# A fused mixture, state-space mixer and mixture kernel: a prologue staged by batch halves, the last mixture placed among the output shares, and a moved bank wait

### What does this kernel compute?

```python
x = x + 0.5 * ffn(layernorm(x))     # mixture: softmax router over 8 heads of rank 16
x = x + attn(layernorm(x))          # the mixer; itself residual + out
x = x + 0.5 * ffn(layernorm(x))     # the same mixture again

# ffn
scores = 8 * softmax(x @ Wr.T + br)
out = 2 * einsum('bshr,hor,bsh->bso', einsum('bsd,hrd->bshr', x, A), B, scores)

# attn
h = x * rsqrt(mean(x * x) + eps) * norm_w
gate, hBC, dt = split(h @ in_proj_w.T)              # 8192, 8192 + 2 * 1024, 128 columns
hid, B, C = split(silu(causal_conv(hBC, conv_w, conv_b)))
dt = softplus(dt + dt_bias)                         # 128 heads of 64, 8 groups of B and C
A_cs = cumsum(-exp(A_log) * dt)                     # within each of 4 chunks of 128 tokens
y = Y_diag + Y_off + D * hid                        # chunked scan: in the chunk, from the chunks before
y = rms_by_group(y * silu(gate)) * gnorm_w
out = x + y @ out_proj_w.T
```

### What was edited?

In the prologue, each stage of the first mixture and of the normed input is issued block by block in an interleaved order on each engine; x comes in four loads in place of two. The low products stay in PSUM. The factor of the mixer's RMS norm is worked out from the variance of the layer norm, in place of a squaring pass. The normed blocks are written by ScalarE (scale and shift) in place of VectorE. Projections, dt, running sums and their writes to DRAM go by batch halves, and the chunk decays are waited for later. In each group's tail the wait for bank X0 stands in front of the square sums instead of the first share. In the last group the share (1, 0) goes ahead of (0, 1), and the gate projection of the first half goes ahead of the chunk states. The second mixture is cut in steps for one block each, and a step is issued after each share of the last group.

```diff
-            sp.wait_ge(cs_ok, 1)
-            sp.dma_start(cs_d, dtS[4][:]).then_inc(scratch_out, 16)
-            sp.wait_ge(dt_act, 5)
+            for b in range(NB):
+                sp.wait_ge(cs_ok, b + 1)
+                sp.dma_start(cs_d[:, b * S:(b + 1) * S], dtS[4][:, b * S:(b + 1) * S]).then_inc(scratch_out, 16)
+            sp.wait_ge(scratch_out, 16 * NB)
+            sp.wait_ge(h_ok, NT)
+            cs_rows(0, 0)
+            cs_rows(0, 1)
+            sp.wait_ge(dt_act, 7)
             for b in range(NB):
                 for c in range(2):
...
+            pe.wait_ge(ident_ok, 1)
+            x_first(0)
+            x_first(1)
+            pe.wait_ge(ffw_in, FFW)
+            low_first(0)
+            for k in range(2, 6):
+                x_first(k)
+                low_first(k - 1)
+            scored_first(0)
+            x_first(6)
+            low_first(5)
+            ffn_first(0)
+            x_first(7)
+            low_first(6)
+            ffn_first(1)
+            low_first(7)
+            ffn_first(2)
+            ffn_first(3)
+            scored_first(1)
+            ffn_first(4)
+            ffn_first(5)
+            h_first(0)
+            ffn_first(6)
+            h_first(1)
+            h_first(2)
+            h_first(3)
+            ffn_first(7)
 
             def first(name, wt, b):
                 ready(pe, name)
                 i = ONCE[name]
                 project(bank(name), wt, b).then_inc(o_full[i[0]][i[1]], 1)
 
+            for k in range(NCH):
+                freed(pe, f"hT{k}")
             pe.wait_ge(wd_lo, 1)
+            first("dt0", WTd, 0)
+            pe.wait_ge(wth_lo, 1)
+            first("h0", WTh, 0)
             pe.wait_ge(wtb_lo, 1)
-            for b in range(NB):
-                for k in range(NCH * b, NCH * (b + 1)):
-                    freed(pe, f"hT{k}")
-                first(f"dt{b}", WTd, b)
-                first(f"bc0{b}", WTf[0], b)
+            first("bc00", WTf[0], 0)
+            h_first(4)
+            h_first(5)
             pe.wait_ge(wtb_lo, 2)
-            for b in range(NB):
-                first(f"bc1{b}", WTf[1], b)
-            pe.wait_ge(wth_lo, 1)
-            for b in range(NB):
-                first(f"h{b}", WTh, b)
-            for name, src, made, n in (("dttok", dtS[2], tok_ok, 1), ("cstok", dtS[4], cs_ok, 1),
-                                       ("dctok", dtS[5], dt_act, 4)):
-                pe.wait_ge(made, n)
+            first("bc10", WTf[1], 0)
+            h_first(6)
+            h_first(7)
+            for k in range(NCH, NT):
+                freed(pe, f"hT{k}")
+            first("dt1", WTd, 1)
+            first("bc01", WTf[0], 1)
+            first("bc11", WTf[1], 1)
+            first("h1", WTh, 1)
+            for name, src, made in (("dttok", dtS[2], tok_ok), ("cstok", dtS[4], cs_ok), ("dctok", dtS[5], dc_ok)):
                 for i in range(2):
+                    pe.wait_ge(made, i + 1)
                     transposes(f"{name}{i}", [src[:, (4 * i + c) * P:(4 * i + c + 1) * P] for c in range(4)])
             for i in range(2):
-                pe.wait_ge(bc_ok, 4)
+                pe.wait_ge(bc_ok, 2 * i + 2)
+                ready(pe, f"Bt{i}")
+                b_tok(bank(f"Bt{i}"), i).then_inc(o_full["X"][i], 1)
+            for i in range(2):
                 freed(pe, f"dctok{i}")
                 cb(psR[:, i], i).then_inc(cb_ok, 1)
-                ready(pe, f"Bt{i}")
-                b_tok(bank(f"Bt{i}"), i).then_inc(o_full["X"][i], 1)
-            for (b, i), n in before_loop.items():
-                pe.wait_ge(o_free[b][i], n)
             pe.wait_ge(const_ok, 1)
...
                     hid_next(1)
+                if last:
+                    gate(0)
                 chunk_states(0)
                 chunk_states(1)
-                gate(0)
+                if not last:
+                    gate(0)
                 gate(1)
                 for b in range(NB):
 
...
+            def mixture(step):
+
+                def at(lag):
+                    j, odd = divmod(step - lag, 2)
+                    return j if not odd and 0 <= j < NT else None
+
+                j = at(7)
+                if j is not None:
+                    freed(pe, f"lsT1{j}")
+                    if j == 0:
+                        pe.wait_ge(l_free["X"][0], 2 * (G - 1) + 1)
+                    ready(pe, f"ffn1{j}")
+                    pe.matmul(bank(f"ffn1{j}"), LST[:, j], BTm[:], start=True, stop=True).then_inc(o_full["X"][0], 1)
+                j = at(6)
+                if j is not None:
+                    pe.wait_ge(ls_ok, 3 + j)
+                    transposes(f"lsT1{j}", [LS[:, j]])
+                j = at(4)
+                if j is not None:
+                    if j == 0:
+                        pe.wait_ge(ffw_in, 2 * FFW)
+                    freed(pe, f"xT1{j}")
+                    ready(pe, f"low1{j}")
+                    low_product(1, j, bank(f"low1{j}")[:, 0:HR + FH]).then_inc(o_full["P"][j % 2], 1)
+                j = at(3)
+                if j is not None:
+                    pe.wait_ge(x3_ok, j + 1)
+                    transposes(f"xT1{j}", [MX[1].XH[:, j, a * P:(a + 1) * P] for a in range(KD)])
...
                             mm = pe.matmul(psD[:, m % 2], y, w[:, kt], start=(hf == 0 and n == 0),
                                            stop=(hf == 1 and n == 11))
                             n += 1
@@ -621,13 +698,14 @@
                 def squares():
 
                     pe.wait_ge(y_step, Y0 + 4 * TPG * (g + 1))
...
 
-                ended("X", 0)
                 share(0, 0)
                 if last:
+                    share(1, 0)
                     share(0, 1)
                     squares()
...
-                    share(m, 0)
+                    if not last or m > 1:
+                        share(m, 0)
+                    if last:
+                        mixture(2 * m)
                     share(m, 1)
+                    if last:
+                        mixture(2 * m + 1)
                 if not last:
...
-            pe.wait_ge(l_free["X"][0], 2 * (G - 1) + 1)
-            pe.wait_ge(l_free["D"][0], 4 * (G - 1) + 4)
-            pe.wait_ge(l_free["D"][1], 4 * (G - 1) + 4)
-            ffn(1)
+            for step in range(2 * NT, 2 * NT + 6):
+                mixture(step)
...
+            for k in range(4):
+                residual(k)
+            act.wait_ge(tab_in, 16 * 6)
+            act.activation(negA[:], negA[:], ACT.Exp).then_inc(a_exp, 1)
+            dt_exp(0)
+            mixer_normed(4)
+            mixer_normed(5)
+            h_turned(4)
+            mixer_normed(6)
+            h_turned(5)
+            mixer_normed(7)
+            hid_taps(0)
+            h_turned(6)
+            h_turned(7)
+            dt_log(0)
+            first_taps(0, 0)
+            first_taps(1, 0)
+            act.wait_ge(rawg_in, 16)
+            hi(raw_g, WTg, wtg_hi)
+            dt_exp(1)
+            dt_log(1)
+            first_taps(0, 1)
+            decay_to_end(0)
+            first_taps(1, 1)
+            hid_taps(1)
+            act.wait_ge(rawh_in, 32)
+            hi(raw_h, WTh, wth_hi)
+            decay_to_end(1)
+            act.activation(dtS[6][:, 0:NT], dtS[4][:, P - 1::P], ACT.Exp).then_inc(dt_act, 1)
...
+                if last:
+                    share_hi(g, 1, 0, last)
...
+                if last:
+                    for step in range(1, 2 * NT + 7):
+                        if step + 2 < 2 * NT:
+                            share_hi(g, (step + 2) // 2, step % 2, last)
+                        mixture(step)
+                    return
...
+            def mixer_argument(i):
+                h4 = slice(4 * i, 4 * i + 4)
+                for k in range(4 * i, 4 * i + 4):
+                    last = aggregated(k)
+                link(last)
+                dve.tensor_scalar(rv[:, 1, h4], bag[:, h4, 1], 1.0 + RMS_EPS, LN_EPS * RMS_EPS, ALU.mult, ALU.add)
+                argument(h4)
+
+            def mixer_shift(i):
+                h4 = slice(4 * i, 4 * i + 4)
+                dve.wait_ge(ln_fac, 5 + i)
+                ln_shift(slice(0, 2), h4)
+                dve.wait_ge(nb_ok, 5 + i)
+                dve.tensor_scalar(rs[:, 0, h4], rs[:, 0, h4], 1.0, None, ALU.add).then_inc(res_ok, 1)
+
+            def weighted(k):
+                dve.wait_ge(hn_ok, k + 1)
+                dve.tensor_tensor(HN[:, k], MX[0].XH[:, k], nwB[:], ALU.mult).then_inc(h_ok, 1)
...
+            logits_first(0)
+            scored_first(0)
+            added_first(0)
+            stats_first(0)
+            added_first(1)
+            stats_first(1)
+            logits_first(1)
+            added_first(2)
+            stats_first(2)
+            added_first(3)
+            link(stats_first(3))
+            mixer_argument(0)
+            scored_first(1)
+            mixer_shift(0)
...
             dt_biased(0)
+            mixer_shift(1)
+            weighted(4)
```

(202 more changed lines are left out.)

498 lines of the change are left out of this document (239 added, 259 removed).

### Where does the old version spend its time?

How to read it: one execution, slowest core, us unless ns; L and a number is a source line. 1 busy time by engine, 2 the same in 40 slices (tenths; PEclk the granted TensorE clock), 3 DMA queues, 4 the chain that set the end, 5 groups by cost and what they waited for, 6 DMA issues and landing times.

```text
span 1682.9 us, 35845 instructions
## 1 busy us (share of the span) xinstructions
PE 1611.8 (96%) x9728; PEld 1354.2 (80%) x9728; DVE 1225.8 (73%) x2301; ACT 1094.7 (65%) x2138; POOL 852.8 (51%) x557
## 2 busy tenths in 40 slices
PE   5779999999999999999999999999999999999998
PEld 3668888888788888888888887888888888888776
DVE  7668874788748885588747886488856887488855
ACT  2468862788538882588628884488726885388822
POOL 1317771377506763177614775067622775157810
PEclk9789999999999999999999999999999999999999
DMA  3043420344104440334204340143302442044301
GB/s 107 19 134 132 137 84 13 107 143 131 44 30 136 149 121 11 91 118 149 69 13 136 124 146 19 56 139 130 112 13 91 133 136 64 13 144 125 109 13 51
DMA packets 72536, 155.31 MB, mean 92 GB/s; under 512 B 9376, under 2 KB 25888, under 8 KB 72480
## 3 DMA queue, kind: packets, MB, share of 16 engines
q1 hardware_dynamic: 72480, 154.75, 29.4%
HBM read 152.09 MB, written 2.62 MB: 92 GB/s over the span
## 4 chain that ended last, share of the span: by engine, by line
PE 84%; DVE 8%; issue 3%; ACT 2%; DMA 1%; DVEq 0%; SPq 0%; POOL 0%; ACTq 0%; POOLq 0%
PE psP L441 44%; PE psD L607 18%; PE psD L577 6%; PE psX L584 5%; PE psX L554 4%; PE psX L533 3%; DVE scores L1137 1%; DVE C_T L1025 1%; DVE yg_split L1121 1%; DVE hidT L1025 1%; PE psX L625 1%; PE psD L481 1%; PE psR L449 1%; PE psP L471 1%; DMA chunk_decays<-chunk_decay 0%
## 5 line engine op out<-in xcount | busy, mean ns | idle before, releaser
L441 PE MATMUL psP<-hT_hi,wt_hid 128*128 128x512 f32 x1024 | 349.9, 403 | 2.1 <-DVE wt_hid L954 2.1
L607 PE MATMUL psD<-wo_hi,yg_split 128*128 128x512 f32 x1024 | 326.8, 394 | 19.2 <-DVE decay_in L1191 12.3
L441 PE MATMUL psP<-hT_hi,wt_gate 128*128 128x512 f32 x1024 | 333.4, 397 | 3.8 <-DVE hidT L1025 3.8
L812 ACT ACTIVATE scores<-scores,neg_cs_tok 128x128 f32<-128x128 f32 x1024 | 320.1, 393 | 0.8
L1025 DVE SCALAR_TENSOR_TENSOR hidT<-psP,conv_w,hidT 128x511 f32<-128x511 f32 (+2 forms) x384 | 287.3, 749 | 39.3 <-ACT hidT L671 15.8
L1320 POOL TENSOR_SCALAR_AFFINE_SELECT scores<-cs_rows 128x1024 f32<-128x1024 f32 x128 | 151.8, 1208 | 258.9 <-PE psD L577 208.5
L1342 POOL TENSOR_TENSOR hid_dt_decay<-hid_dt,decay_tok 128x384 f32<-128x384 f32 x128 | 104.5, 835 | 314.7 <-DVE hid_dt L1147 275.7
L788 ACT ACTIVATE yg_split<-yg 128x512 fp32r<-128x512 f32 x128 | 80.7, 631 | 269.7 <-PE psD L607 210.8
L607 PEld LDWEIGHTS psD<-wo_hi,yg_split 128*128 128x128 f32 x1024 | 193.6, 189 | 65.0 <-issue 17.0
L441 PEld LDWEIGHTS psP<-hT_hi,wt_gate 128*128 128x128 f32 x1024 | 193.9, 189 | 42.5 <-DVE hidT L1025 4.0
L441 PEld LDWEIGHTS psP<-hT_hi,wt_hid 128*128 128x128 f32 x1024 | 192.5, 188 | 40.4 <-issue 2.5
(11 more groups left out here) (156 smaller groups left out, 2790.0 us busy)
## 6 DMA issues: line engine op xcount, KB each, us to landing
cs_rows<-running_sums SPq DMA_DIRECT2D x128, 512.0 KB, 5.1
decay_rows<-running_sums SPq DMA_DIRECT2D x128, 192.0 KB, 3.3
raw_hid<-in_in_proj_t SPq DMA_DIRECT2D x66, 256.0 KB, 2.6
raw_gate<-in_in_proj_t SPq DMA_DIRECT2D x64, 256.0 KB, 5.5
wo_raw<-in_out_proj_t SPq DMA_DIRECT2D x64, 256.0 KB, 2.9
residual<-in_x SPq DMA_DIRECT2D x2, 1024.0 KB, 6.8
raw_b<-in_in_proj_t SPq DMA_DIRECT2D x8, 256.0 KB, 2.6
raw_c<-in_in_proj_t SPq DMA_DIRECT2D x8, 256.0 KB, 2.7
```

Source lines behind the costliest of these rows:

```text
L441: last = pe.matmul(dst, w, h[:, a, cols], start=(n == 0), stop=(n == 3 * KD - 1))
L607: mm = pe.matmul(psD[:, m % 2], y, w[:, kt], start=(hf == 0 and n == 0), stop=(hf == 1 and n == 11))
L812: last_i = act.activation(LM[:, h, b, c], LM[:, h, b, c], ACT.Exp, bias=nct[:, k, bass.ds(2 * t + h, 1)])
```

### How fast was the old version?

| | before |
|---|---|
| median of 3 runs | 1683.75 us |
| profiled execution's own time | 1685.03 us |
| its span | 1682.9 us |
| TensorE matmuls (PE), busy | 1611.8 us, 96% |
| VectorE (DVE), busy | 1225.8 us, 73% |
| ScalarE (ACT), busy | 1094.7 us, 65% |
| GpSimd (POOL), busy | 852.8 us, 51% |
| mean granted TensorE clock | 0.987 |
| HBM traffic | 154.7 MB, 92 GB/s |

### What was expected?

The prediction took TensorE (96% busy) to bound the loop over tiles, with gains only where it idles: 20 (prologue) + 10 (group tails) + 2 + 3 (end) = 35 us off 1683.75, about 1649 us, range 1637 to 1664 us.

### Did it help?

The edit saved 1.0% of the run time.

The changed kernel takes 1667.05 us (median of 4 runs, 1665.41 to 1668.39) against 1683.37 us before. The ratio is 0.9897, with a 95% interval of 0.9880 to 0.9915: faster by about 1%. The forecast was 1649 us with a range of 1637 to 1664 us, so the direction came true and the size did not.

A forecast was written before the change was run, and what follows sets the result against it.

The forecast's parts named there:

- The 20 us for the prologue: Prologue: pipelining by blocks and halves, with chunk decays off the first tile's path, saves 20 us, with 10 to 28 possible.
- the mixer's input would start some 20 us earlier: Prologue: pipelined by blocks and halves, the mixer's input, whose transposes started at 48.5 us, should start some 20 us earlier.
- the bound that the forecast took from VectorE's busy time: Prologue: VectorE is busy about 70 us of the first 110, so no more than 20 us was counted.
- the chunk decays no longer stand before the first tile: Prologue: the chunk decays, returning by DMA from 94.5 to 102.8 us, would no longer precede the first tile.
- The forecast's 104.4 us for the first exponentials: Prologue, kernel before: the first tile's exponentials were said to start at about 104.4 us.
- The 10 us for the group tails: Group tails: 12.3 us of first-share waits for bank X0 over 7 tails would be hidden, saving 10 us.
- may give some back: Group tails: the half-block behind the hidden bank reads needs the gated last tile; 10 us taken against 12.3 us of waits.
- 3 us for the share and the gate projection moved ahead: End: the share and gate moved ahead fill about 3 us, including the 2.3 us wait for the decayed hid.
- 2 us for the second mixture among the shares: End: mixture work moves among the shares, but the last block's drain replaces most of the saving: about 2 us.
- The way to the other side: Last 16 shares each wait some 2.5 us, 40 us in all, prologue orders stall: about 1690 us; slower by over 0.3%: 0.02.

### Why was the prediction right or wrong?

The forecast summed four savings: 20 us in the prologue, 10 us in the group tails, and 2 and 3 us at the end, 35 us in all. Measured were 12.8 us in the prologue, 1.8 us in the group tails (of which 1.6 look like chance) and 3.4 us at the end: the two profiles differ by 18.0 us and the medians by 16.3.

**What the gain is: the prologue, and in it chiefly the order of the chunk decays.** 12.8 of the 18.0 us lie ahead of TensorE's first score product, the point where the first tile stands fully in work. Before, the chunk decays were written to DRAM in columns of 4 bytes, the rows of running sums were loaded behind those writes, and ScalarE stood idle for 9.5 us until everything had come back. The change loads the rows ahead of the writes and waits for the decays that come back only inside the first tile. With this order alone put in the kernel before, it took 1677.0 us (ratio 0.9966) and the first score product came 7.0 us earlier. With this order alone taken out of the changed kernel, it took 1678.3 us (ratio 0.9971), 11.2 us more than the changed kernel, and the first score product came 9.1 us later. So the order holds 7.0 to 9.1 of the 12.8 us, and the staging by blocks and halves the rest. Each landmark comes from a single profile: the first score product lay between 102.2 and 108.4 us in four profiles with this same prologue.

**The 20 us for the prologue were too many, by two steps that failed.** The first is that the mixer's input would start some 20 us earlier. Its transposes started at 41.9 us in place of 48.5, only 6.6 us earlier (at 40.4 to 42.3 us in five other profiles with this staging). The stretch from TensorE's first transposes of x to them, the first mixture, still takes 33.3 us in place of 35.5, although VectorE is busy for 16.4 us of it in place of 28.0: the bound that the forecast took from VectorE's busy time was not the one that held. Further on the lead shrinks: the second half's projection of dt, without which the four writes cannot start, begins 4.2 us earlier (63.4 us in place of 67.5), and the writes 4.0 us earlier. In the trace TensorE runs three other projections of the first half (2.7 to 3.0 us each) between the two projections of dt, and the transposes of the last two input blocks start at 60.6 us, behind those projections; before, the last block's started at 59.4 us. That this order costs the rest was not tried.

The second failed step is that the chunk decays no longer stand before the first tile. Their return does not, but the four writes do: ScalarE waits for them before its first operation and was idle for 4.7 us. With that wait moved to the first operation that overwrites the bytes, the idle time went and TensorE's wait ahead of the gate projection went (2.0 us; 3.2 us in a repeat of the changed kernel). That kernel took 1664.1 us against 1668.1 us for the changed kernel beside it; the two intervals overlap, so the gain in time is likely and not shown. The forecast's 104.4 us for the first exponentials is the start of the table load ahead of them; they start at 105.7 us, and no term hangs on it.

**Those four writes are slow.** They took a median of 7.8 us from issue to landing at 0.5 KB each, while a write of running sums with 256 KB took 2.0 us. Part of that is probably company: the median was 6.1 and 6.8 us in the two profiles where no rows of running sums are loaded just ahead of them, and 7.4 to 8.7 us in the six where they are. The rest goes with the writes themselves, 128 pieces of 4 bytes each and four in a row; whether the size of the pieces or the queueing of the four is the reason was not tried. The Trainium skill, "DMA: Bandwidth & Descriptors", section "Anatomy of one DMA — SWDGE (gpsimd) path", puts the fixed cost of a transfer issued by GpSimd at about 2 us, mostly the receipt of the write at the target; these writes are issued by SyncE. The 256 KB write lies near that figure, the four small ones far above it, and the measurement decides.

**The 10 us for the group tails were the step that failed most: measured, 0 us.** Bank X0 is a part of TensorE's output memory that VectorE must have read; TensorE waited for that before a group's first share (twelve matmuls). The forecast counted the 12.3 us of waits for bank X0 as hidden under the share and the projections, and named the share behind them, which needs the gated last tile, only as something that "may give some back". It gave back all. With the wait put back where it was, the changed kernel took 1666.5 us (ratio 0.9910, interval 0.9891 to 0.9928), the same as without, and the period from tail to tail was 194.8 to 195.0 us with either place of the wait. In each tail one wait of 1.7 us had become one of 0.5 us, for VectorE's addition, and one of 0.9 us, for the last tile; each share that starts behind a wait takes about 0.3 us more than one that does not, so two short waits cost what one longer one did. What really held the tail was GpSimd's work on the last tile, 2.7 and 2.4 us in a row. With that work on VectorE, which did the two operations in 0.95 and 1.23 us, each tail was 1.2 us shorter and the kernel took 1657.6 us. The forecast should have laid the length of the other chain beside that of TensorE's work (one share and two projections, 8.2 us) before it called the wait a gain: from the end of the bank reads, the share with the last tile could not start for 8.1 us.

Seven groups still came out 1.8 us shorter by their landmarks. 1.6 us of that is in the first tail alone, where TensorE ran at half its clock for some 3 us in the one profile of before. We take that for chance, and not for the change: in the kernel before with the decays' order alone changed, the same wait of 1.8 us stood there and the clock stayed full.

**The end: one term was too small, the other had the wrong sign.** The forecast took 3 us for the share and the gate projection moved ahead. Up to the last score product the last group gained 4.2 us: the 2.3 us wait for the decayed hid is gone, and so are the 2.0 us that the state products and gate projections behind it took longer at a lower granted clock. The share moved ahead gave nothing that shows: TensorE waits 1.9 us for VectorE's addition, which now stands behind a second split, and 1.2 us ahead of the share (0, 1), 3.1 us in all where it waited 3.0 us before.

The forecast took 2 us for the second mixture among the shares. Behind the last score product time was lost instead: to the end it takes 80.5 us in place of 79.8. TensorE waits 2.7 us for the first normed block, and the last block's drain is a chain through four engines. The loss is probably larger than this pair of profiles says: four other profiles with the same end took 80.4 to 82.2 us, and the kernel before with the decays' order alone changed took 78.5 us. So the end gave 3.4 us here in place of 5, and less by the other profiles. No experiment undid this part alone, so its pieces are told apart by the landmarks only.

**The way to the other side** was that every one of the last shares would wait for a round trip through three engines. It did not happen: behind the wait for the first normed block, which ends at 1605.0 us, the remaining shares of the last group and the mixture's products run without a gap up to 1642.7 us.

### What carries over to other kernels?

A wait that stands on the critical engine is worth its length only up to the next wait in line, and a second stop has a price of its own: before counting it, measure from the same starting point to when the next consumer's inputs are ready through the other engines. If that is within tenths of a microsecond of the critical engine's own work, shorten the other chain first. And when a result makes a round trip through DRAM ahead of a loop, look at three things apart: what is queued behind it, where its return is really needed, and where its source is really overwritten.

### What did the runs show of the hardware?

At full clock a share of twelve matmuls takes 2.72 us in a running stream and 3.0 to 3.1 us behind a wait, whether that was 0.5 or 1.7 us long.

The granted TensorE clock differed between profiles of the same instructions. Before, in the first tail (each line is a stretch: its length, busy time and number of each engine, granted clock, DMA share, GB/s):

```profile
240.00:241.00 1.00, 0.45 (x2) 0.42 (x3) 1.00 (x3) 0.00 (x0) 0.20 (x1) 1.00 0.00 0
241.00:242.00 1.00, 1.00 (x5) 0.78 (x4) 0.87 (x2) 0.00 (x0) 1.00 (x1) 0.75 0.00 0
242.00:243.00 1.00, 1.00 (x4) 0.77 (x3) 0.00 (x0) 0.00 (x0) 1.00 (x1) 0.50 0.00 0
```

The share there took 4.6 us. The six later tails of that profile, and the first seven tails of the changed kernel with the wait for bank X0 put back, had waits of 1.7 to 1.8 us and full clock. In the last tail the changed kernel waited 1.9 us ahead of its first share in both of its profiles; the share then took 3.0 us in one and 4.6 us in the other. In the prologue it matters more: gate projection to first score product took 5.6 us where the granted clock was 1.00 from 90 to 110 us (ScalarE's wait moved), and 7.3 and 8.4 us in two profiles of the changed kernel, where TensorE had just waited 2.0 and 3.2 us and the clock from 100 to 110 us was 0.88 and 0.71. With the last tile's work on VectorE it waited 2.1 us there and then took 5.7 us, at a granted clock of 1.00. Two levels, 1.2 and 2.4 GHz, are mixed in those means. So a wait in the prologue can cost its length once more, and does not always.

VectorE's split of a last tile, usually 0.69 us, takes 1.89 us in the tail, while GpSimd squares the same tile:

```profile
428.30 1.89 POOL L1580 TENSOR_TENSOR yg_squared<-yg 128x1024 f32<-128x1024 f32 x1
```

```profile
428.86 1.89 DVE L1355 TENSOR_TENSOR yg_split<-yg,yg_split 128x512 fp32r<-128x512 f32 x1 [4.93 <-ACT yg_split L929]
```

The Trainium skill, "SBUF — State Buffer", section "SBUF: two separate sides", says that VectorE and GpSimd share a port pair: of a VectorE operation with two SBUF inputs and a GpSimd operation that reads SBUF, the one that starts first holds it for its whole length while the other waits. The lines agree: VectorE's operation begins inside GpSimd's and ends 0.56 us behind it, close to its usual length. No run here took the squaring away to show it.
